# Rotated keys and queries of a vision transformer: moved between SBUF tiles by four direct copies instead of through HBM

## The diff under test

The store to `relay` and the load back are replaced by four copies of 64 rows each, from `turned` straight into `keys` or `queries`: one for each head parity hp and each half h, writing 8 rows of the destination. The wait of GpSimd for a free `turned` buffer, and the waits of ScalarE and TensorE for keys and queries, now count these copies. SyncE issues 48 transfers here where it issued 42.

```diff
-            def store_turned(m):
-
+            def move_turned(m):
+
+                c, q = divmod(m, 2)
+                half, image = divmod(c, PER_GROUP)
+                at, here = image * PAIR_ROWS, slice(half * CHUNK, half * CHUNK + CHUNK)
                 need(sp, "turned_c", 2 * m + 2)
                 for hp in range(2):
-                    to = relay[m * PAIR_ROWS + hp * 16:m * PAIR_ROWS + hp * 16 + 16, :].rearrange("(h d) (p c) -> (d p) h c", h=2, p=HEAD_PAIRS)
-                    sp.dma_start(to, turned[hp * 64:hp * 64 + 64, m % 2, :, :]).then_inc(S[f"relay_out{m % 2}"], 16)
-
-            def load_turned(m):
-
-                c, q = divmod(m, 2)
-                half, image = divmod(c, PER_GROUP)
-                need(sp, f"relay_out{m % 2}", 32 * (m // 2) + 32)
-                at, here = image * PAIR_ROWS, slice(half * CHUNK, half * CHUNK + CHUNK)
-                if q:
-                    sp.dma_start(queries[at:at + PAIR_ROWS, :, here], relay[m * PAIR_ROWS:(m + 1) * PAIR_ROWS, :].rearrange("r (p c) -> r p c", p=HEAD_PAIRS)
-                                 ).then_inc(S[f"relay_in{half}"], 16)
-                else:
-                    for hp in range(2):
-                        rows = relay[m * PAIR_ROWS + hp * 16:m * PAIR_ROWS + hp * 16 + 16, :]
-                        sp.dma_start(keys[at + hp * 16:at + hp * 16 + 16, :, hp, here], rows.rearrange("r (p c) -> r p c", p=HEAD_PAIRS)
-                                     ).then_inc(S[f"relay_in{half}"], 16)
-
-            for m in range(2 * CHUNKS + 1):
-                if m < 2 * CHUNKS:
-                    store_turned(m)
+                    for h in range(2):
+                        rows = slice(at + hp * 16 + h * 8, at + hp * 16 + h * 8 + 8)
+                        to = queries[rows, :, here] if q else keys[rows, :, hp, here]
+                        sp.dma_start(to, turned[hp * 64:hp * 64 + 64, q, h, :]).then_inc(S[f"moved{q}"], 16)
+
+            for m in range(2 * CHUNKS):
+                move_turned(m)
                 if m % 2 == 1 and m // 2 + 1 in PROJECT_PARTS:
                     parts(PROJECT_PARTS[m // 2 + 1])
-                if m >= 1:
-                    load_turned(m - 1)
...
-                    need_first(pool, f"relay_out{m % 2}", 32 * (m // 2))
+                    need_first(pool, f"moved{m % 2}", 64 * (m // 2))
...
-                    act.wait_ge(S[f"relay_in{g // HALF_GROUPS}"], 16 * 3 * PER_GROUP)
+                    turned_in(act, g // HALF_GROUPS)
...
-                    pe.wait_ge(S[f"relay_in{g // HALF_GROUPS}"], 16 * 3 * PER_GROUP)
+                    turned_in(pe, g // HALF_GROUPS)
```

More of the change, by code:

```diff
@@ L80, in build @@
 def build(nc, patch_rows, patch_cols, consts, w_proj, rows_pack, row_tiles, wd, wq, wk, wv_o, cols_pack, rope, w_router,
-          expert_weights, expert_rows, out, relay, x2_rows, weight_hi, weight_lo):
+          expert_weights, expert_rows, out, x2_rows, weight_hi, weight_lo):
     f32, f32r, i32 = mybir.dt.float32, mybir.dt.float32r, mybir.dt.int32
@@ L250, in build @@
             "lat_ps lat_ready rope_ps rope_c "
-            "bias_ps bias_ready lat_wide keys_zeroed turned_c relay_out0 relay_out1 relay_in0 relay_in1 "
+            "bias_ps bias_ready lat_wide keys_zeroed turned_c moved0 moved1 "
             "attn_zero router_ps router_ready queries_ready scores_ps v_ps v_ready max_c less_c exp_c sums_c probs_ready resid_biased "
@@ L336, in x2_rows_stored, with turned_in @@
             eng.wait_ge(S["c_stored"], 64)
+        def turned_in(eng, half):
+            for b in range(2):
+                eng.wait_ge(S[f"moved{b}"], 64 * PER_GROUP * (half + 1))
         def bank_read(n):
@@ L568, in _ @@
             for b in range(2):
-                pool.wait_ge(S[f"relay_out{b}"], 32 * CHUNKS)
+                pool.wait_ge(S[f"moved{b}"], 64 * CHUNKS)
             pool.memset(v_blocks[:, :, :, HEADS:, :], 0.0).then_inc(S["attn_zero"], 1)
@@ L1642 @@
     args["out"] = nc.dram_tensor("out", (ALL_TOKENS + 128, DIM), f32, kind="ExternalOutput").ap()
-    args["relay"] = nc.dram_tensor("relay", (2 * CHUNKS * PAIR_ROWS, HEAD_PAIRS * CHUNK), f32, kind="Internal").ap()
     args["x2_rows"] = nc.dram_tensor("x2_rows", (ALL_TOKENS + 128, XROW), f32, kind="Internal").ap()
```

## The program it belongs to

```
ct_q  = x @ Wd_q_w + Wd_q_b
query = heads(ct_q @ Wu_q_w + Wu_q_b) + heads(rope(ct_q @ Wq_r_w + Wq_r_b, cos, sin))
ct_kv = x @ Wd_kv_w + Wd_kv_b
key   = heads(ct_kv @ Wu_k_w + Wu_k_b) + heads(rope(x @ Wk_r_w + Wk_r_b, cos, sin))
value = heads(ct_kv @ Wu_v_w + Wu_v_b)
attn  = softmax(query @ key.T / scale) @ value          # 16 heads of 16
h = h + attn @ Wo_w + Wo_b
h = h + experts(layernorm(h))                           # 8 experts, 2 per token
```

## The kernel as it stood

| what | value |
|---|---|
| median of 3 runs (range) | 900.66 us (899.66 to 904.03) |
| the profiled execution: its own time, its span | 905.65 us, 903.9 us |
| TensorE busy (matmul) | 763.4 us, 84% of the span |
| VectorE, ScalarE, GpSimd busy | 586.2, 483.1, 407.5 us |
| the chain that ended last, by engine | PE 63%, DMA 17%, DVE 8% |
| of it, `weight_lo<-raw_part` and `raw_part<-expert_weights` | 7% and 6% |
| first writes of the twelve `turned` tiles (L554), first and last start | 154.4 and 205.6 us |
| `relay<-turned`: 24 issues of 203.5 KB, median from issue to landing | 4.5 us |
| `keys<-relay`: 12 issues of 203.5 KB; `queries<-relay`: 6 of 407.0 KB | 6.0 and 5.9 us |
| DMA, mean over the span | 175 GB/s |

### Its profile

The page is one execution under the profiler, slowest core; times in us unless marked ns, Lnnn a source line. Parts: engine busy times, 40 slices in busy tenths (PEclk is TensorE's granted clock), DMA queues, the critical chain, the costliest instruction groups (busy, mean ns, idle before and its releaser), DMA issues.

```text
span 903.9 us, 16975 instructions
## 1 busy us (share of the span) xinstructions
PE 763.4 (84%) x4298; PEld 635.8 (70%) x4299; DVE 586.2 (65%) x1566; ACT 483.1 (53%) x988; POOL 407.5 (45%) x434
## 2 busy tenths in 40 slices
PE   2876727994879899889589999999799999999992
PEld 2654514553778788866378888888698888888881
DVE  0577784672557877789356776667567667667772
ACT  2466632322667667645345565565455655655640
POOL 5022232543645546510924555555355455445543
PEclk9998866996899999988889999999999999999996
DMA  9578761998667667776059471473712111851111
GB/s 312 154 241 291 268 216 68 288 250 218 213 224 242 215 235 245 236 287 219 25 238 350 141 276 31 120 283 80 294 41 30 30 25 30 333 174 31 31 13 17
DMA packets 54412, 158.53 MB, mean 175 GB/s; under 512 B 9972, under 2 KB 28532, under 8 KB 47940
## 3 DMA queue, kind: packets, MB, share of 16 engines
q1 hardware_dynamic: 42900, 130.94, 42.2%
q0 software_dynamic: 8448, 11.72, 7.4%
q10 hardware_dynamic: 2992, 15.07, 5.2%
HBM read 104.00 MB, written 53.71 MB: 174 GB/s over the span
## 4 chain that ended last, share of the span: by engine, by line
PE 63%; DMA 17%; DVE 8%; issue 4%; POOL 3%; ACT 3%; SPq 1%; ACTq 0%; DVEq 0%; POOLq 0%
PE banks L1508 9%; PE banks L1510 9%; PE banks L1509 9%; DMA weight_lo<-raw_part 7%; DMA raw_part<-expert_weights 6%; PE banks L1526 5%; PE banks L1527 4%; PE banks L1528 4%; PE banks L1517 4%; PE banks L1313 3%; POOL raw_part L541 2%; PE banks L1343 2%; PE banks L1348 2%; DMA const<-consts 2%; PE banks L1355 2%
## 5 line engine op out<-in xcount | busy, mean ns | idle before, releaser
L1508 PE MATMUL banks<-up_sb,xsT_hi 128*128 x352 | 144.3, 410 | 9.4 <-DVE xsT_lo L1200 4.3
L840 ACT ACTIVATE hid<-banks 128x512 f32<-128x512 f32 x88 | 52.8, 599 | 174.7 <-PE banks L1510 174.7
L541 POOL TENSOR_TENSOR raw_part<-raw_part,hi_part 128x512 fp32r<-128x512 f32 x72 | 90.2, 1273 | 123.8 <-ACT hi_part L664 123.7
L1510 PE MATMUL banks<-up_sb,xsT_lo 128*128 x352 | 139.4, 396 | 0.0
L1509 PE MATMUL banks<-up_sb,xsT_hi 128*128 x352 | 139.0, 395 | 0.0
L1205 DVE SCALAR_TENSOR_TENSOR hid<-gate_sb,hid 128x512 f32<-128x512 f32 x88 | 85.1, 967 | 80.9 <-ACT gate_sb L841 79.9
L1526 PE MATMUL banks<-down_sb,hidT_hi 128*128 x352 | 104.7, 298 | 3.2 <-DVE hidT_lo L1210 3.2
L1527 PE MATMUL banks<-down_sb,hidT_hi 128*128 x352 | 101.0, 287 | 0.0
L1528 PE MATMUL banks<-down_sb,hidT_lo 128*128 x352 | 100.8, 286 | 0.0
L637 POOL DMA_INDIRECT out<-y_out,x_token x44 | 70.4, 1599 | 36.7 <-POOL y_out L634 34.0
L629 POOL TENSOR_TENSOR y_norm<-y_norm,down_sb 128x256 f32<-128x256 f32 x44 | 32.3, 735 | 120.7 <-DVE y_norm L1249 120.6
(11 more groups left out here) (212 smaller groups left out, 1783.4 us busy)
## 6 DMA issues: line engine op xcount, KB each, us to landing
raw_part<-expert_weights SPq DMA_DIRECT2D x36, 512.0 KB, 4.7
weight_hi<-hi_part SPq DMA_DIRECT2D x36, 512.0 KB, 5.6
weight_lo<-raw_part SPq DMA_DIRECT2D x36, 512.0 KB, 6.3
up_sb<-weight_hi SPq DMA_DIRECT2D x12, 1024.0 KB, 8.1
up_sb<-weight_lo SPq DMA_DIRECT2D x12, 1024.0 KB, 10.4
up_sb<-expert_rows SPq DMA_DIRECT2D x8, 1024.0 KB, 13.9
x_in<-patch_rows ACTq DMA_DIRECT2D x11, 672.0 KB, 6.4
xT<-patch_cols ACTq DMA_DIRECT2D x11, 666.0 KB, 7.8
```

The lines of the kernel that those rows point to most:

```text
L541: ins = pool.tensor_tensor(part.bitcast(f32r), part, hi_part[:, q % 2, i * 512:(i + 1) * 512].bitcast(f32), ALU.subtract)
L840: A(hid[:, c, :], bank[2 * c][:, :], ACT.Gelu).then_inc(S["gelu_c"], 1)
L1508: mm(dst, xsT[0][:, par, k, :], up_weight(e, t, 0, at, 512), start=False, stop=True, skip_group_check=True)
L1510: ins = mm(dst, xsT[1][:, par, k, :], up_weight(e, t, 0, at, 512), start=False, stop=True, skip_group_check=True)
```

## A guess before measuring

The prediction took the chain to run mostly on TensorE until about 200 us, with stage 2's transfers hidden and only the handover to stage 3 on the path: 900.7 - 3.0 = 897.7 us, range 893.0 to 902.0.

## Timing with the edit

Run time went up by 3.2%.

| | before | after |
|---|---|---|
| median (range) | 900.64 us (899.66 to 904.03) | 929.52 us (929.28 to 931.19) |
| ratio, 95% interval | | 1.0318 (1.0288 to 1.0347) |
| span of the profiled execution | 903.9 us | 928.0 us |
| GpSimd's first writes of the 12 turned tiles, first to last start | 154.4 to 205.6 us | 154.5 to 228.3 us |
| load of the next weight part at the end of stage 2 | 214.00 us | 233.75 us |

The change made the kernel 3.2% slower: the medians lie 28.9 us apart. Up to the start of stage 2 the two traces agree.

The account below looks back on a forecast made before the run.

Parts of the forecast that it names:

- Inside stage 2 the transfers are hidden, and halving them brings nothing.: Stage 2: SyncE waits for GpSimd (12.9 us, eleven waits), so halving the transfers there was to gain nothing by itself.
- The rival: Stage 2: slow eight-partition copies make GpSimd wait; 5.5 us a half adds 9 us, about 907 us; slower by over 0.5%: 0.11.
- The part's load leaves 3.0 us earlier.: Handover from stage 2 to 3: next weight part's load issued at 211.0 us instead of 214.0, gaining 3.0 us.
- The last copies then need not have landed.: Start of stage 3: the first groups read the other half of the keys, so the last copies may still be under way.
- An earlier first load pulls all of stage 3 forward.: Stage 3: SyncE waits throughout for the weight-part sequence (90.7 us, 21 waits), so the 3.0 us carries through to the experts.

## Looking back

### Why the prediction was wrong

**The outcome and its main cause.** The kernel went from 900.64 to 929.52 us (ratio 1.0318, 1.0288 to 1.0347), because each of the four direct copies of a tile writes 8 rows of SBUF that lie next to each other. Copies of this form kept about half of the 16 DMA engines busy and moved 77 GB/s in a stretch of their own (104 GB/s in another, with few other pieces). A turned tile of 416,768 B needs 5.4 us at 77 GB/s, and GpSimd had produced one each 4.65 us. With only the rows of each copy spread in steps of four, the same copies, on no more engines, ran in 74 ns a packet in place of 159, and the kernel took 0.9991 of the time before (0.9955 to 1.0027). It takes both, the direct copy and the packed rows: with the way through HBM kept and only the loads back cut to 8 neighbouring rows each, a packet took 80 ns on average of stores and loads, and that kernel's smaller loss (ratio 1.0136, 1.0068 to 1.0204) stands in its chain of waits above all as issues on SyncE (52% of the chain from 190 to 230 us).

**"Inside stage 2 the transfers are hidden, and halving them brings nothing."** This is the step that failed. It rested on SyncE's short waits for GpSimd before the change (12.9 us in eleven waits), which show that the queue that issues was ahead. They say nothing of how long the new transfers take. The forecast gave the new transfers no more time than the old ones, but those write an HBM buffer, and then 16 or 32 SBUF rows to a load. After the change GpSimd waited 29.7 us in seven waits for copies out of its buffer, tiles came each 6.7 us, and from the first to the last tile stage 2 took 73.8 us instead of 51.2, 22.6 us more.

**The rival was named and mis-sized.** The prediction gave the slow copies as the strongest way to the other side, at 5.5 us a tile and 907 us, and set it aside because the store and the load had moved the same bytes twice in the time. That argument fails: the bytes had halved, but the rate fell from 291 GB/s (190 to 200 us before, other transfers included) to 77. The copies alone need 4.0 to 5.4 us (at 104 and 77 GB/s), at most about the 5.5 of the rival. What it left out is that the weight parts use the same engines. Three parts are loaded and stored during the stage, and with them a tile took 6.7 us: 11 x 2.05 = 22.6 us and not 9. How much of the 2.05 us is the parts' was not measured on its own.

**"The part's load leaves 3.0 us earlier."** Measured from GpSimd's last write of a turned tile, it left after 3.6 us where it had left after 6.6: exactly the term. It was lost more than seven times over to the stage ahead of it: 22.6 + 0.1 (a later start) - 3.0 = 19.7, and the load moved from 214.00 to 233.75 us.

**"The last copies then need not have landed."** Not so for GpSimd, which clears a part of an attention operand only when all copies have landed: it waited 8.3 us for them (3.9 us for the last store before) and went on at 239.47 us. That was still ahead of the landing of the part's load at 240.96, so this did not set the time.

**"An earlier first load pulls all of stage 3 forward."** Not borne out. With the rows in steps of four the load left 2.2 us earlier than before (211.77 us against 214.00; the stage had begun 0.7 us later). The first of the 22 groups of attention added its result 1.9 us earlier (238.7 against 240.6), the last one only 0.1 us earlier (398.6 against 398.7), and the first expert matmul came at 439.1 us against 439.4. So the gain was lost within stage 3. The forecast had put 90.7 us of waits for the store of a part down to stage 3, but that is the sum over the whole span. From 212 to 400 us of the kernel before, SyncE waits longer for the results of attention, which it also stores (us in total, times, longest us):

```profile
SPq L459 <- DVE resid L1067: 50.5, 22, 6.2
SPq L364 <- DMA weight_lo<-raw_part: 29.3, 12, 6.8
```

So the sequence of parts feeds not only itself. TensorE's granted clock was lower there in some stretches (0.94 against 1.00 from 272 to 302 us) and higher in others (0.77 against 0.72 from 212 to 242), and what took the gain stays open. The ratio of 0.9991 does not show a gain of 0.33% either (its interval does not exclude one). In the changed kernel another 4.5 us were lost between that load and the first expert matmul (229.9 us against 225.4): 1.4 of them are the first load, which took 7.21 us instead of 5.81 behind the copies. TensorE was busy 191.5 us instead of 189.5 in this part, at a lower granted clock (30 to 90 us behind the load, 0.89 and 0.94 where it had been 0.94 and 1.00); the rest stays open.

**Why half of the engines, and why the place matters.** The Trainium skill, "DMA: Bandwidth & Descriptors", section "Why a DMA increments its semaphore by 16 and not by 1", says that a transfer runs on the largest number of engines up to 16 that divides the slowest dimension of both sides. For 64 source and 8 destination rows that is 8; the trace agrees, with a busy share of 52.7% in a stretch full of copies. Copies from 56 source to 16 destination rows gave a share of 0.4 to 0.5 as well, and copies from 64 to 16 rows one of about 1.05. But the engine count alone is no explanation: those 56-row copies ran on as few engines and did not slow the stage, and copies from 64 rows to the same 16 rows on all the engines took 211 ns a packet against 84.

The Trainium skill, "SBUF — State Buffer", section "Door 1: The DMA port swizzle", says that DMA bandwidth depends on how many of 16 ports the partitions reach, and that four neighbouring partitions share one. By that rule 8 neighbouring rows reach two ports, steps of two reach four and steps of four reach eight, and the order of the three runs (159, 94, 74 ns a packet) agrees. Its figure of about 27 GB/s for a port gives an estimate of 54 GB/s for two, and the trace has 77 in one stretch and 104 in another; the measured rates decide. The four copies of a tile overlap, so more than two ports may have been in use at a time. The ports of the written rows are not the whole explanation either: loads from HBM into 8 neighbouring rows, four in a row as well, reach the same ports, and in a stretch of only such loads and stores a packet took 80 ns. What is shown is that the place of the written rows sets the speed of these direct copies; why it does so for them and not for the loads stays open.

### What to carry to other kernels

A direct copy is not faster because it drops a hop: cost it by which rows it writes and how many engines can carry it, and compare that with the interval at which its buffer is needed, other traffic on the same engines included. Where a layout is free (here the order of the 32 contracted rows is, as long as keys and queries share it), try to spread the destination rows of each small direct copy instead of packing them together. Cutting a transfer into more pieces also has its price on the queue that issues them: with six issues a tile instead of three or four, the way through HBM took 1.4% more time (0.7 to 2.0%). A producer that does not wait today tells nothing of a new transfer's length.

### What the runs showed of the hardware

The packets of a DMA show crowding in their own duration, even while a good part of the engines stands idle: 1628 B pieces took 159 ns on average with half of the engines writing into 8 neighbouring rows and 74 ns with as many writing into every fourth row of 32; with all engines on 16 rows it was 189 to 211 ns. The way through HBM with loads to 8 neighbouring rows had 80 ns.

Other transfers pay too. In the stretch 150 to 210 us a weight part of 512 KB landed 11.6 us after its issue (median) where it had been 6.0, its two stores 12.1 and 13.1 us against 6.3 and 7.0. From 171 to 174 us of the changed kernel only weight pieces were moved, at a busy share of 47%: about half of the engines were still at the parts while the others were idle. That fits with a part's share on the engines that also carry the copies being served behind them.

TensorE's granted clock fell in part of the longer stage 2. In the kernel before it was 1.00 in each ten microseconds from 160 to 200 us, that is 2.4 GHz, with TensorE busy throughout. After the change, columns: stretch, length, then busy us of PE, PEld, DVE, ACT and POOL, the granted clock, DMA share, GB/s:

```profile
160.00:170.00 10.00, 10.00 (x31) 5.54 (x30) 6.86 (x12) 1.08 (x3) 1.77 (x2) 1.00 0.85 141
170.00:180.00 10.00, 5.75 (x13) 2.81 (x12) 3.83 (x7) 3.02 (x5) 4.26 (x4) 0.84 0.66 139
180.00:190.00 10.00, 7.57 (x22) 3.81 (x20) 5.60 (x10) 0.80 (x1) 3.46 (x4) 0.99 0.74 167
190.00:200.00 10.00, 8.71 (x17) 4.68 (x18) 4.76 (x8) 2.22 (x5) 4.33 (x5) 0.66 0.51 104
200.00:210.00 10.00, 10.00 (x30) 5.50 (x30) 6.77 (x12) 2.18 (x4) 3.53 (x4) 1.00 0.72 103
210.00:220.00 10.00, 7.38 (x22) 3.83 (x21) 4.90 (x9) 3.02 (x5) 4.26 (x4) 1.00 0.66 172
```

The levels are 1.00 and 0.50 of full speed, 2.4 and 1.2 GHz; a value between is the mean of a stretch that has both. The mean was 0.84 in the ten microseconds in which TensorE, busy without a break up to 170 us, idled for 4.25. It was 0.99 in the next ten and 0.66 from 190 to 200 us, after 2.43 us of idling in the ten before. From 210 to 220 us it stayed at 1.00 with 2.62 us of idling, so these rows give no simple rule. In the stretch with 0.66 TensorE did 17 matmuls in 8.71 us of busy time, where at full clock it did 30 in 10. TensorE's total busy time rose from 763.4 to 771.9 us for the same 4298 matmuls.
